# Last tile's y rounded on two engines, clipped by VectorE, and TensorE given multiplications in its last wait

## The diff under test

For tile 31 alone, VectorE rounds the first 1024 columns of y while ScalarE rounds the other 1024, and VectorE instead of ScalarE takes both transposed halves out of PSUM. It subtracts a constant and clips in one instruction, so that the values come out with the other sign: the factor dd is negated and the matmul of column sums is left out. Between tile 30's last matmul and tile 31's transposes TensorE runs 27 float32 matmuls of a matrix of ones by the identity (128x128 by 128x128) into a PSUM bank that is no longer used; their result is read by nobody.

```diff
--- before.py
+++ after.py
@@ -274,6 +274,7 @@
         sums_done = sem("sums_done")
         sum_steps = sem("sum_steps")
         sums_made = sem("sums_made")
+        last_half_rounded = sem("last_half_rounded")
 
         cond0_done = sem("cond0_done")
         xc0_ready = sem("xc0_ready")
@@ -361,6 +362,10 @@
 
             return isinstance(u, int) and tile >= TILES - 2
 
+        def is_final(u, tile):
+
+            return isinstance(u, int) and tile == TILES - 1
+
         def x1_of(u, tile):
 
             return x_sb[(tile + 1) % 2] if is_last(u, tile) else x1[tile % 2]
@@ -697,7 +702,8 @@
                     if first(u, tile):
                         pool.wait_ge(w_col, DOWN + 1)
                     hold()
-                    nc.gpsimd.tensor_scalar(c("dd", par), c("ymx", par), wcol[:, DOWN, 3:4], 1.0, ALU.mult, ALU.mult)\
+                    nc.gpsimd.tensor_scalar(c("dd", par), c("ymx", par), wcol[:, DOWN, 3:4],
+                                            -1.0 if is_final(u, tile) else 1.0, ALU.mult, ALU.mult)\
                         .then_inc(chain_y, 1)
 
             def step(u, i):
@@ -1022,7 +1028,8 @@
 
             def round_y(u, tile):
                 act.wait_ge(chain_y, done(u, tile, 4, 3))
-                nc.scalar.activation(fly1, fly1, ACT.Copy, scale=c("yq", tile % 2), bias=MAGIC_LOW)\
+                part = fly1[:, INNER // 2:] if is_final(u, tile) else fly1
+                nc.scalar.activation(part, part, ACT.Copy, scale=c("yq", tile % 2), bias=MAGIC_LOW)\
                     .then_inc(yr_ready, 1)
 
             def step(u, i):
@@ -1289,8 +1296,6 @@
                 take_y(0, 30, 0)
                 take_y(0, 30, 1)
                 round_y(0, 31)
-                take_y(0, 31, 0)
-                take_y(0, 31, 1)
 
             schedule(act, step, finish)
 
@@ -1508,6 +1513,21 @@
                 dve.wait_ge(chain_y, done(u, tile, 4))
                 nc.vector.scalar_tensor_tensor(y_sb[par][:, :], bank("down")[:, :], c("dd", par),
                                                x1_of(u, tile)[:, :], ALU.mult, ALU.add).then_inc(y_ready, 1)
+
+            def round_last():
+
+                dve.wait_ge(chain_y, done(0, TILES - 1, 4, 3))
+                part = fly1[:, :INNER // 2]
+                nc.vector.tensor_scalar(part, part, c("yq", (TILES - 1) % 2), MAGIC_LOW, ALU.mult, ALU.add)\
+                    .then_inc(last_half_rounded, 1)
+
+            def take_last(n):
+
+                dve.wait_ge(ht1_done, done(0, TILES - 1, 2, n + 1))
+                dve.wait_ge(ffn1_done, done(0, TILES - 2, 4, 2 * n + 2))
+                nc.vector.tensor_scalar(hq1_t[:, 8 * n:8 * n + 8, :].rearrange("p k t -> p (k t)"),
+                                        bank("y", n)[:, :].bitcast(F16), HALF, 127.0, ALU.subtract, ALU.min)\
+                    .then_inc(hq1_ready, 1)
 
             def step(u, i):
                 if first(u, i):
@@ -1830,6 +1850,9 @@
                 butterfly4(0, 31)
                 amax_y(0, 31)
                 residual2(0, 30)
+                round_last()
+                take_last(0)
+                take_last(1)
                 residual2(0, 31)
 
             schedule(dve, step, finish)
@@ -1985,11 +2008,17 @@
                 bank_free("h", n, u, tile)
                 turn(bank("h", n)[:, :].bitcast(F16), low(hid_of(u, tile)), 8 * n, 8, ident_16, ht0_done)
 
-            def partial(dst, x_t, w_t, n, product_sem):
+            def work_in_last_wait():
+
+                pe.wait_ge(fly_done, done(0, TILES - 1, 10, 2))
+                for _ in range(27):
+                    nc.tensor.matmul(bank("had", 2)[:, 0:P], ones[:, :], ident[:, :], start=True, stop=True)
+
+            def partial(dst, x_t, w_t, n, product_sem, starts=True):
 
                 for k in range(4 * n, 4 * n + 4):
                     last = nc.tensor.matmul(dst[:, :], x_t[:, k, :], w_t[:, k, :],
-                                            start=(k == 0 and w_t is not down_t), stop=(k == KI - 1))
+                                            start=(k == 0 and starts), stop=(k == KI - 1))
                 last.then_inc(product_sem, 1)
 
             def second(u, tile, n):
@@ -2001,7 +2030,10 @@
                 partial(bank("second"), hq0_t, w2_t, n, ffn0_done)
 
             def turn_y(u, tile, n):
-                pe.wait_ge(yr_ready, done(u, tile, 1))
+                if n == 0 and is_final(u, tile):
+                    pe.wait_ge(last_half_rounded, 1)
+                else:
+                    pe.wait_ge(yr_ready, done(u, tile, 1))
                 bank_free("y", n, u, tile)
                 turn(bank("y", n)[:, :].bitcast(F16), low(fly1), 8 * n, 8, ident_16, ht1_done)
 
@@ -2011,8 +2043,9 @@
                 pe.wait_ge(hq1_ready, done(u, tile, 2, n // 2 + 1))
                 if n == 0:
                     bank_free("down", 0, u, tile)
-                    nc.tensor.matmul(bank("down")[:, :], sum_factors[:, :], sum_rows[:, :], start=True, stop=False)
-                partial(bank("down"), hq1_t, down_t, n, ffn1_done)
+                    if not is_final(u, tile):
+                        nc.tensor.matmul(bank("down")[:, :], sum_factors[:, :], sum_rows[:, :], start=True, stop=False)
+                partial(bank("down"), hq1_t, down_t, n, ffn1_done, is_final(u, tile))
 
             def step(u, i):
                 if first(u, i - 4):
@@ -2388,6 +2421,7 @@
                 down(0, 30, 1)
                 down(0, 30, 2)
                 down(0, 30, 3)
+                work_in_last_wait()
                 turn_y(0, 31, 0)
                 turn_y(0, 31, 1)
                 down(0, 31, 0)
```

## The computation

```python
def act_quant(x):                       # per token, 8 bits
    scale = 128 / clip(max(abs(x), axis=-1), 1e-5)
    return clip(round(x * scale), -128, 127) / scale
...
x = x + ffn0(cond0(x))                  # 512 -> 2048 -> 512, ternary weights
xc = cond1(x)                           # a 64x64 matrix for each sample
gate, up = act_quant(xc) @ tern(w_gate).T, act_quant(xc) @ tern(w_up).T      # 2048 wide
y = fwht(silu(gate) * up)               # normalized Walsh-Hadamard transform over 2048
x = x + act_quant(y) @ tern(w_down).T   # back to 512
```

## The kernel as it stood

| | before |
|---|---|
| time, median of 3 runs | 1032.82 us (1031.89 to 1033.7) |
| the profiled execution | 1029.96 us, span 1028.1 us |
| busy: PE, DVE, ACT, POOL | 924.9, 919.9, 928.1, 431.9 us |
| PE after tile 30's last matmul, 1007.6 to 1016.0 us | idle but for one wait |
| granted TensorE clock, 1005.0 to 1009.0 us | 1.00 |
| 1009.0 to 1010.0 us | 0.82 |
| 1010.0 to 1011.0 us, and 1016.0 to 1023.0 us | 0.50 |
| 1023.0 to 1024.0 us, 1024.0 to 1025.0 us | 0.86, 1.00 |
| 8 transposes of f16 blocks 128x128 at 1001.71 us, clock 1.00 | 0.62 us |
| the first 8 of tile 31, at 1016.33 us, clock 0.50 | 1.05 us |
| matmul of the column sums for tile 31, at 1018.65 us | 0.58 us |
| last VectorE step of tile 31 | 1024.90 us, takes 0.75 us |

### Its profile

How to read it: one execution, slowest core, us unless ns; L and a number is a source line. 1 busy time by engine, 2 the same in 40 slices (tenths; PEclk the granted TensorE clock), 3 DMA queues, 4 the chain that set the end, 5 groups by cost and what they waited for, 6 DMA issues and landing times. The chain is left out here.

```text
span 1028.1 us, 19417 instructions
## 1 busy us (share of the span) xinstructions
PE 924.9 (90%) x5788; PEld 549.2 (53%) x5886; DVE 919.9 (89%) x965; ACT 928.1 (90%) x1073; POOL 431.9 (42%) x814
## 2 busy tenths in 40 slices
PE   1557699999999999999999999999999999998994
PEld 0434455555555555555555555555555555555562
DVE  2988889999999999999999999999999999999874
ACT  6888879999999999999999999999999999999752
POOL 0023344444445545544454545545544453443310
PEclk9977899999999999999999999999999999999997
DMA  9791000100111111101001111111101010000000
GB/s 358 257 400 33 24 11 23 34 23 24 35 34 34 33 33 33 33 23 32 32 13 33 33 33 33 33 33 33 33 22 32 14 46 23 22 23 24 11 11 21
DMA packets 32495, 52.33 MB, mean 51 GB/s; under 512 B 12228, under 2 KB 12484, under 8 KB 31044
## 3 DMA queue, kind: packets, MB, share of 16 engines
q1 hardware_dynamic: 32452, 51.79, 14.7%
HBM read 43.39 MB, written 8.39 MB: 50 GB/s over the span
## 5 line engine op out<-in xcount | busy, mean ns | idle before, releaser
L1926 PE MATMUL pB<-gate_up_t,xq_t 128*128 128x512 bf16 x993 | 235.2, 379 | 2.3 <-ACT arena L999 0.5
L1926 PEld LDWEIGHTS pB<-gate_up_t,xq_t 128*128 128x128 bf16 x1024 | 98.7, 98 | 114.2 <-ACT arena L999 0.9
L1926 PE MATMUL pB<-w_t,xq_t 128*128 128x512 bf16 x505 | 132.9, 386 | 17.5 <-ACT arena L990 10.9
L1914 PE MATMUL pB<-ident,arena 128*128 128x128 f16 (+1 forms) x1520 | 132.5, 239 | 12.5 <-ACT arena L1025 9.5
L1914 PEld LDWEIGHTS pB<-ident,arena 128*128 128x128 f16 (+1 forms) x1520 | 120.7, 113 | 33.0 <-ACT arena L1025 11.1
L1979 PE MATMUL pB<-had,arena 128*128 128x128 f32 x1024 | 133.4, 278 | 1.2 <-ACT arena L999 0.7
L1979 PEld LDWEIGHTS pB<-had,arena 128*128 128x128 f32 x1024 | 125.1, 192 | 14.7 <-ACT arena L990 5.0
L1991 PE MATMUL pB<-down_t,arena 128*128 128x512 bf16 x481 | 125.6, 385 | 2.2 <-issue 0.8
L1991 PE MATMUL pB<-w_t,hq_t 128*128 128x512 bf16 x483 | 120.1, 380 | 4.1 <-ACT hq_t L968 1.4
L1389 DVE TENSOR_TENSOR arena<-arena 128x1024 f32<-128x1024 f32 x96 | 117.3, 1222 | 3.6 <-PE pB L1914 0.8
L1390 DVE TENSOR_TENSOR arena<-arena 128x1024 f32<-128x1024 f32 x96 | 116.7, 1216 | 0.0
(11 more groups left out here) (129 smaller groups left out, 1848.7 us busy)
## 6 DMA issues: line engine op xcount, KB each, us to landing
x<-in_x_dram SPq DMA_DIRECT2D x32, 256.0 KB, 2.7
xb<-in_x_dram SPq DMA_DIRECT2D x32, 256.0 KB, 2.6
out_dram<-arena SPq DMA_DIRECT2D x32, 256.0 KB, 2.0
gate_up_t<-in_L_ffn_w_dram SPq DMA_DIRECT2D x4, 1024.0 KB, 8.8
arena<-in_L_ffn_w_dram SPq DMA_DIRECT2D x4, 1024.0 KB, 13.2
arena<-in_L_ffn_w_gate_dram SPq DMA_DIRECT2D x4, 1024.0 KB, 19.4
arena<-in_L_ffn_w_up_dram SPq DMA_DIRECT2D x4, 1024.0 KB, 8.0
arena<-in_L_ffn_w_down_dram SPq DMA_DIRECT2D x4, 1024.0 KB, 10.0
```

The source lines that it names most:

```text
L1914: last = nc.tensor.transpose(dst[:, b * P:(b + 1) * P], src[:, (first + b) * P:(first + b + 1) * P], eye[:, :])
L1926: last = nc.tensor.matmul(dst[:, :], x_t[:, k, :], w_t[:, k, n * D:(n + 1) * D], start=(k == 0), stop=(k == KD - 1))
```

## On the chip

The edit hardly moved the run time (-0.46%).

The changed kernel takes 1027.18 us (median of 6 runs, 1026.21 to 1029.19), the kernel before 1032.48 us (6 runs, 1031.27 to 1033.7): ratio 0.9954, 95% interval 0.9943 to 0.9964, or 5.3 us by the medians. It is faster in both.

A forecast was written before the change was run, and what follows sets the result against it. The prediction took tile 31's serial tail as the bound: shorter rounding, transposes, take, no sums' matmul and full-clock matmuls start VectorE's last step at 1020.0 instead of 1024.90 us, saving about 4.9 us: 1027.9 us, between 1026.4 and 1030.7 us.

The forecast's parts named there:

- the sums' matmul: Tile 31, between take and last matmuls: the matmul of column sums, 0.58 us, is gone from the path.
- the shorter steps: Tile 31's serial tail: rounding about 0.65 instead of 2.00 us, take 0.68 instead of about 1.1, sums' matmul of 0.58 gone.
- VectorE's half of the rounding: Tile 31, after the factor's arrival: VectorE rounds 1024 columns in about 0.65 us instead of ScalarE's 2.00 us.
- A take: Tile 31, after the transposes: taking a half from PSUM costs 0.68 us on VectorE instead of about 1.1 us.
- The clock should then stay at 1.00: TensorE after the added matmuls: full clock through tile 31, transposes 0.62 instead of 1.05 us, sixteen matmuls in 3.5 us.
- the size of the added work: TensorE's wait before tile 31's transposes: 27 matmuls, two records each, take about 7.2 us from 1007.6 to near 1014.8 us.
- ways to no gain: Added float32 matmuls fail to hold the clock up, or overrun the rounding; time within 0.2% had chance 0.10.
- the forecast stretch of 5.7 us: Tile 31's tail, from the factor's arrival at 1014.27 us to VectorE's last step, forecast to start at 1020.0 us.
- The estimate for no gain from the clock: Tile 31 at half clock until 7 us after the transposes start: matmuls end near 1022.9 us, 2 us saved, 1030.8 us.

The follow-up runs named there:

- second comparison: The changed kernel unedited, run again beside the follow-up kernels, against the kernel before: 1027.38 us beside 1031.50 us, ratio 0.9963.

## Afterwards

### Why the prediction was right, and where a step of it missed

**The main cause.** The time went down because the last tile's work, which lies in series with nothing beside it, was made shorter, and TensorE's clock was kept up for part of it. By the parts run alone: with only the VectorE steps (rounding split, takes moved, the sums' matmul gone) the kernel took 1028.65 us, with only the 27 added matmuls 1029.82 us, with both 1027.38 us, beside 1031.50 us before on the same chip. So the shorter steps are worth 2.85 us alone and 2.4 on top of the added matmuls; the added matmuls 1.7 us alone and 1.3 on top. Both parts are clear of no change. By the medians the shorter steps are the larger one, but the intervals of the two ratios (0.9963 to 0.9984, 0.9974 to 0.9993) overlap.

**Time and direction: right.** Forecast were 1027.9 us and a gain of 4.9 us; measured were 1027.18 us and 5.3 us, and 4.1 us in the second comparison. The path was the right one: the factor of quantization, rounding, 8 transposes, a take, 16 matmuls, the last VectorE step.

**The shorter steps: mechanism right, sizes near.** VectorE's half of the rounding was forecast at 0.65 us, from half of a 2048-wide row, and took 0.75: half a row cost more than half of the whole row's 1.28 us. A take was forecast at 0.68 us and took 0.69. ScalarE's own half took 1.15 us and did not matter, since the second transposes came later. In VectorE: DVE Perf Modes, section on the perf-mode tier table, the Trainium skill puts a float32 tensor-and-scalar operation between SBUF tensors in a twofold mode and gives 1227 ns for 2048 elements. The trace agrees within 5%: such operations took 1279 ns here, where the largest-magnitude reduction of as many elements took 2.29 us. Removing the sums' matmul was forecast at its 0.58 us; at full clock its row is 0.37 us, so part of that term belonged to the clock.

**"The clock should then stay at 1.00": this step failed.** In the first profile of the changed kernel it held through the transposes and then fell to half (1.2 GHz) from about 1016.2 to 1019.6 us, so that 15 of the 16 last matmuls took 4.84 us, where 16 had been forecast at 3.5; from the factor's arrival to the last VectorE step were 7.62 us, forecast 5.7. Two things were missed. The first is the size of the added work. It was taken from 16 records of Hadamard matmuls in 2.12 us, 132 ns each and 7.2 us for all 54; they took 6.19 us and left 1.5 us idle instead of about 0.2. Those 16 records are two groups of eight, and the trace of the kernel before has one group alone just ahead of them:

```profile
995.24 1.06 PE L1979 MATMUL pB<-had,arena 128*128 128x128 f32 x8
```

Eight records took 1.06 us and 54 took 6.19, so 46 more cost 5.13 us, 0.112 us each: the break between the groups and the end of each had been counted with every record. The second thing is that the start of the added matmuls is not fixed. In a second profile tile 30's matmuls ran partly at half clock and took 1.7 us more, the added ones left no gap, and the clock held: 6.02 us. That the gap of 1.5 us let the clock fall is argued from this and not shown. It fell in one profile only, and with the added matmuls alone it stayed at 1.00 through idle times of 1.06 and 0.85 us. And in four of eight profiles, one of them of the kernel before, it fell at 1005.5 to 1006.6 us, behind idle times of at most 0.73 us.

With 33 added matmuls the clock held in both profiles, with 6.01 us in one; in the other they overran and TensorE came to the transposes 1.4 us after their input was ready, 7.33 us. That overrun was one of the ways to no gain that the prediction named: it is real with 33, in one execution of two profiled, and that execution still took less than the kernel before beside it (1028.71 and 1030.39 us, one of each).

**What made up for it.** The forecast gain was counted from one profile of before, an execution of 1029.96 us, faster than all six of its timed runs (1031.27 us and more), with 10.63 us from the factor to the last step. A second profile, of 1033.08 us, had 11.28 us there, with its matmuls at half clock for longer: 16 in 6.29 us, 5.64 in the first. The mean over two profiles each is 10.95 us before and 6.82 after, 4.1 us less. Against these means the forecast stretch of 5.7 us was 1.1 us too short and its base 0.3 us too short, so a part of the miss cancelled. The second comparison's 4.1 us is what the stretch explains. That the first one gave 5.3 us, above the forecast, is in part luck: where the other 1.2 us arose is not shown. When the factor arrives differs by 2.7 us between the profiles (1014.00 to 1016.74 us), and single executions differ as much.

**The estimate for no gain from the clock** was 1030.8 us, 2 us saved. Without the added matmuls the kernel saved 2.85 us. Its profile has 7.83 us from the factor to the last step, 2.8 less than the first profile of before: 2.2 us lie ahead of the last matmuls, at half clock in both, and 0.6 in those matmuls, as the clock rose sooner (16 in 5.01 us instead of 5.64). So about 2.2 us do not depend on the clock, near the 2 us of the estimate.

In the profiles the clock rose in these last stages only while TensorE worked. In the two of the kernel before it rose 7.0 and 8.3 us after the last tile's transposes had begun, and it had fallen 2.1 and 5.1 us after the last matmul ahead of the wait. On the rise, TensorE: Matmul & The Clock Gate, section Part 1: The HAM clock gate, says in the Trainium skill that "the default state is throttled, and activity releases the throttle", and that the point at which the clock rises varies from run to run with the phase at the kernel's start. The traces agree that it varies; that the phase is the reason no run here shows.

### What to carry to other kernels

Where a program's last piece has nothing beside it, each step on its chain counts in full: look for an engine that does the step in less (a float32 half in 0.75 us instead of a whole in 2.00 us), and for constants that can be folded away. Filler matmuls can keep TensorE's clock up ahead of such a tail (1.3 to 1.7 us here), but size them by rows of two lengths, so that breaks and ends are not counted with every record, and look at several profiles. With too few the clock fell behind a gap of 1.5 us in one profile, too many delayed the real work by 1.3 us in another, and their start moves with the clock too. A stretch that hangs on the clock can differ by over a microsecond between executions of one kernel (7.62 and 6.02 us here), so one profile is no base for a sum of a few microseconds.

### What the runs showed of the hardware that was not expected

- In one profile of the changed kernel the clock fell 2.9 us after the added matmuls' end, although the transposes had run in between, and stayed at half for 3.4 us of nearly unbroken matmuls.
- In four of eight profiles (two of them with 33 or 27 added matmuls on top of the change, one of before, one of the added matmuls alone) the clock was at half for some of tile 30's last matmuls, where the other four had 1.00. The same four, and no other, had 0.72 over 964 to 970 us, so they differ from the rest long before the last tile. Nothing in this change acts at either place.
- Repeated float32 matmuls at clock 1.00 cost 0.112 us a record: 54 took 6.19 us and 66 took 7.53 us, with one constant weight matrix. The Hadamard ones, whose weights change, fit the same cost within a group (8 in 1.06 us).
